# Attention scores from one folded query-key matrix, with the values in two banks and a new order of the work

**Profile.** How to read it: one execution, slowest core, us unless ns; L and a number is a source line. 1 busy time by engine, 2 the same in 40 slices (tenths; PEclk the granted TensorE clock), 3 DMA queues, 4 the chain that set the end, 5 groups by cost and what they waited for, 6 DMA issues and landing times.

```text
span 748.7 us, 12585 instructions
## 1 busy us (share of the span) xinstructions
PE 630.7 (84%) x3568; PEld 483.6 (65%) x3594; DVE 585.5 (78%) x1426; ACT 563.1 (75%) x1204; POOL 475.5 (64%) x689
## 2 busy tenths in 40 slices
PE   6759789868779999998999999999989999864452
PEld 1537567747467877786778787868777787642221
DVE  1857699665888788887989788988898888878663
ACT  2567587375878997997889898889888988774431
POOL 1571528645868596856586867675857784766733
PEclk9989899979989999999999999999999999996966
DMA  9969334601001002101210211121101012000100
GB/s 324 353 248 340 117 125 177 159 1 38 27 21 57 16 5 82 36 16 57 79 36 1 84 42 39 39 62 56 58 20 52 1 31 71 27 22 0 50 0 28
DMA packets 19843, 56.18 MB, mean 75 GB/s; under 512 B 2304, under 2 KB 4160, under 8 KB 19008
## 3 DMA queue, kind: packets, MB, share of 16 engines
q1 hardware_dynamic: 19488, 54.88, 21.9%
q10 hardware_dynamic: 288, 0.52, 0.2%
HBM read 51.06 MB, written 4.33 MB: 74 GB/s over the span
## 4 chain that ended last, share of the span: by engine, by line
PE 24%; DVE 9%; issue 8%; POOL 6%; ACT 4%; DMA 1%; POOLq 0%; DVEq 0%; SPq 0%; ACTq 0%
PE bank L1548 8%; PE bank L1611 5%; PE bank L1602 4%; PE bank L1528 2%; PE bank L1696 2%; POOL arena L709 2%; PE bank L1541 1%; PE bank L1711 1%; POOL arena L742 1%; DMA arena<-rows_d 1%; PE bank L1520 1%; DVE qu_am L1054 1%; DVE arena L1044 1%; DVE arena L1034 1%; DVE arena L1239 1%
## 5 line engine op out<-in xcount | busy, mean ns | idle before, releaser
L1602 PE MATMUL bank<-arena,w 128*128 128x256 f32 x512 | 121.0, 386 | 2.0 <-ACT arena L837 1.4
L1611 PE MATMUL bank<-arena,w 128*128 128x256 f32 x512 | 116.8, 382 | 4.1 <-ACT arena L872 4.1
L1602 PEld LDWEIGHTS bank<-arena,w 128*128 128x128 f32 x512 | 96.0, 192 | 18.7 <-ACT arena L837 2.8
L1611 PEld LDWEIGHTS bank<-arena,w 128*128 128x128 f32 x512 | 95.1, 190 | 18.3 <-ACT arena L872 6.4
L742 POOL TENSOR_TENSOR arena<-arena,rows 128x1024 f32<-128x1024 f32 x32 | 75.4, 2363 | 16.6 <-ACT arena L954 16.5
L1696 PE MATMUL bank<-tern_wm,arena 128*128 128x512 bf16 x230 | 65.8, 378 | 18.4 <-DVE arena L1239 8.9
L1528 PE MATMUL bank<-ident,arena 128*128 128x128 f32 x448 | 69.1, 284 | 9.2 <-ACT arena L924 3.1
L1548 PE MATMUL bank<-arena 128*128 128x256 f32 x256 | 63.9, 393 | 8.1 <-ACT arena L865 5.9
L709 POOL TENSOR_TENSOR arena<-arena,rows 128x512 f32<-128x512 f32 x48 | 60.3, 1276 | 16.2 <-DVE arena L1044 7.8
L1528 PEld LDWEIGHTS bank<-ident,arena 128*128 128x128 f32 x448 | 53.0, 145 | 24.9 <-DVE arena L1188 6.0
L1021 DVE BATCH_NORM_STATS2 ln_st<-arena 128x6 f32<-128x256 f32 x128 | 47.7, 414 | 22.1 <-DMA arena<-x_dram 12.2
(11 more groups left out here) (205 smaller groups left out, 1623.2 us busy)
## 6 DMA issues: line engine op xcount, KB each, us to landing
arena<-wa_dram SPq DMA_DIRECT2D x17, 768.0 KB, 6.0
arena<-rows_d SPq DMA_DIRECT2D x32, 384.0 KB, 3.8
arena<-x_dram SPq DMA_DIRECT2D x16, 256.0 KB, 3.6
arena<-rows_d SPq DMA_DIRECT2D x16, 256.0 KB, 4.2
out_dram<-arena SPq DMA_DIRECT2D x16, 256.0 KB, 4.3
arena<-Wc_dram SPq DMA_DIRECT2D x2, 1024.0 KB, 6.6
w<-W_dram SPq DMA_DIRECT2D x2, 1024.0 KB, 9.6
arena<-wm_dram SPq DMA_DIRECT2D x1, 2048.0 KB, 9.1
```

The costliest lines, as they stand in the source:

```text
L1602: last = te.matmul(bank[3 - q % 2][:, m * S:(m + 1) * S], w1[:, k, (2 * q + m) * P:(2 * q + m + 1) * P], h2T[:, k, :], start=k == 0, stop= ...
L1611: last = te.matmul(bank[3][:, c * S:(c + 1) * S], w2[:, k, c * P:(c + 1) * P], g[:, k, :], start=k == 0, stop=k == HC - 1)
```

**Timings so far.**

- median of three runs: 752.88 us
- the profiled execution: 750.71 us
- its span: 748.7 us
- mean granted TensorE clock: 0.951
- PE busy: 630.7 us (84%), 3568 instructions
- PEld busy: 483.6 us (65%)
- DVE busy: 585.5 us (78%), 1426 instructions
- ACT busy: 563.1 us (75%), 1204 instructions
- POOL busy: 475.5 us (64%)

**Task.**

```python
cond = concatenate([t, c]) @ Wc + bc
a1, g1, be1, a2, g2, be2 = split(cond, 6)
h = layernorm(x, ln1_g, ln1_b) * (1 + g1) + be1
Q = h @ Wq + bq
K = h @ Wk + bk
V = h @ Wv + bv
scores = einsum('bsd,btd->bst', Q, K) / sqrt(256)
x = x + a1 * (softmax(scores) @ V)
h = layernorm(x, ln2_g, ln2_b) * (1 + g2) + be2
x = x + a2 * gelu(gelu(h @ W1 + b1) @ W2 + b2)
# then L1: conditioning net of ternary layers ("ada"), a gated scan (i, f, g, o) and a gated MLP,
# each on activations rounded to 8-bit steps and weights rounded to -1, 0, 1
```

**Patch.** Wq times Wk transposed, divided by 16, is computed once on the chip and put in place of Wq. A batch then multiplies hT by this matrix, adds Wk bq / 16 as the bias, and takes the scores of the result against hT itself; the product with Wk and its copy are gone. The other bias term, h Wq bk / 16, is computed as a 257th column of Wv, and VectorE uses it with bq bk / 16 when it makes the bias of the exp. The two token blocks of v go to bank 0 and bank 1, each with a copy of its own; hT and v have two buffers instead of one, kT has none. `ORDER` is another list from its first line on (160 lines replaced). In its start the parts of the fold stand between the conditioning parts, and the first conditioning matmul (ada0) and the first q product wait for the end of the fold.

```diff
-load_cond0 load_cond2 load_cond3 load_x:0 load_cond1 load_g0 ada_c load_qkv vec2 load_wa2 cond_mm0 ln1_moments:0 cond_sb0
...
+cond_sb2 abs_wa0 cond_mm3 load_wa3 fold_T store_rows0 fold_q sum0 load_a0 cond_sb3 xn1T:0 load_a1 fold_k mean0 ada0_T
+round_wa1 fold_mm ada0_qT ln1_moments:1 tern_wa0 fold_m hT:0 abs_wa2 load_rows0:0 tern_wa1 fold_c vec2 ada0_mm abs_a0 q_mm:0
+ada0_y load_a3 v1_mm:0 ada1_z load_rows0:1 qT:0 xb:0 load_mlp ada1_sq v1:0 v0_mm:0 abs_wa3 ada1_r load_x:2 s_mm:0 v0:0 load_a2
...
-        wq, wk, wv = (sb(n, [P, C, D]) for n in ("wq", "wk", "wv"))
+        wq, wk = (sb(n, [P, C, D]) for n in ("wq", "wk"))
+        wv = sb("wv", [P, C, D + 1])
...
-        xb, xn1, hT, qT, kT, v, prob, probT = (take2(0, T, D) for _ in range(8))
+        xb, xn1, qT, prob, probT = (take2(0, T, D) for _ in range(5))
+        v = [take2(0, T, D + 1) for _ in range(2)]
+        hT = [take2(0, C, S) for _ in range(2)]
+        wqT, wkT = prob, probT
...
+            def fold_c(_):
+                act.wait_ge(s["fold_mm"], 4)
+                sc.activation(wv[:, :, D], bank[6][:, 2:4], ACT.Copy, scale=D ** -0.5)
+                sc.activation(folded[:, :], bank[6][:, 0:5], ACT.Copy, scale=D ** -0.5).then_inc(s["fold_sb"], 1)
+
+            def fold_out(j, out, k, scale):
+                def part(_):
+                    act.wait_ge(s["fold_mm"], j)
+                    sc.activation(out, bank[k][:, 0:out.shape[-1]], ACT.Copy, scale=scale).then_inc(s["fold_sb"], 1)
+                return part
...
-            def evac_k(b):
-                wait(dve, s["k_mm"], b)
-                wait(dve, s["s_mm"], b.back(1))
-                for c in range(C):
-                    last = ve.tensor_scalar(kT[:, c, :], bank[0][:, c * S:(c + 1) * S], bk[:, c:c + 1], None, ALU.add)
-                last.then_inc(s["kT_ready"], 1)
-
-            def evac_v(b):
-
-                wait(dve, s["v_mm"], b)
-                wait(dve, s["av_mm"], b.back(1))
-                wait_dma(dve, rows0_loaded, b)
-                ve.tensor_tensor(v, halves(1), rows0[b.p][:, 0, :].unsqueeze(1).broadcast_to([P, T, D]),
-                                 ALU.mult).then_inc(s["v_ready"], 1)
+            def evac_v(j):
+                def part(b):
+                    wait(dve, s["v1_mm" if j else "v_mm"], b)
+                    wait(dve, s["av_mm"], b.back(2))
+                    wait(dve, s["nbias_ready"], b.back(2), 3, 3)
+                    wait_dma(dve, rows0_loaded, b)
+                    if b.i < 2:
+                        dve.wait_ge(s["consts_built"], 7)
+                    ve.tensor_tensor(v[b.p][:, j, :], bank[1 - j][:, 0:D + 1], rows0[b.p][:, D:2 * D + 1], ALU.mult).then_inc(s["v_ready"], 1)
+                return part
...
-                wait(dve, s["nbias_ready"], b, 1, 2)
-                ve.tensor_scalar(nbias[:, :], smax[:, :], -(D ** -0.5), None, ALU.mult).then_inc(s["nbias_ready"], 1)
+
+            def row_bias(b):
+                wait(dve, s["v_ready"], b, 2, 2)
+                wait(dve, s["nbias_ready"], b, 1, 3)
+                ve.scalar_tensor_tensor(out=rmax[:, :], in0=smax[:, :], scalar=folded[:, 4:5], in1=v[b.p][:, :, D],
+                                        op0=ALU.add, op1=ALU.add).then_inc(s["nbias_ready"], 1)
+                wait(dve, s["nbias_ready"], b, 2, 3)
+                ve.scalar_tensor_tensor(out=nbias[:, :], in0=v[b.p][:, :, D], scalar=folded[:, 4:5], in1=rmax[:, :],
+                                        op0=ALU.add, op1=ALU.subtract).then_inc(s["nbias_ready"], 1)
...
-                feature_major(1, wq, hT, s["q_mm"])
-
-            def k_mm(b):
-                if b.i == 0:
-                    pe.wait_ge(s["qkv_loaded"], 48)
-                wait(pe, s["hT_ready"], b)
-                feature_major(0, wk, hT, s["k_mm"])
-
-            def v_mm(b):
-                wait(pe, s["qT_ready"], b)
-                token_major(1, hT, wv, C, s["v_mm"])
+                feature_major(1, wq, hT[b.p], s["q_mm"])
+
+            def v_mm(j):
+                def part(b):
+                    if b.i == 0:
+                        pe.wait_ge(s["fold_sb"], 5)
+                    if j:
+                        wait(pe, s["hT_ready"], b)
+                    else:
+                        wait(pe, s["qT_ready"], b)
+                        wait(pe, s["probT_ready"], b.back(1))
+                    for k in range(C):
+                        last = te.matmul(bank[1 - j][:, 0:D + 1], hT[b.p][:, k, j * P:(j + 1) * P], wv[:, k, :],
+                                         start=k == 0, stop=k == C - 1)
+                    last.then_inc(s["v1_mm" if j else "v_mm"], 1)
+                return part
+
+            def fold_T(_):
+                pe.wait_ge(s["consts_built"], 2)
+                pe.wait_ge(s["qkv_loaded"], 48)
+                for bk_, w in ((6, wq), (7, wk)):
+                    for a in range(C):
+                        for k in range(C):
+                            last = te.transpose(bank[bk_][:, a * D + k * P:a * D + (k + 1) * P], w[:, k, a * P:(a + 1) * P], ident[:, :])
+                    last.then_inc(s["fold_mm"], 1)
+
+            def fold_mm(_):
+                pe.wait_ge(s["fold_sb"], 3)
+                for m in range(C):
+                    for k in range(C):
+                        last = te.matmul(bank[1][:, m * D:(m + 1) * D], wqT[:, k, m * P:(m + 1) * P], wkT[:, k, :], start=k == 0, stop=k == C - 1)
+                last.then_inc(s["fold_mm"], 1)
+                for o, w, x in ((0, wkT, bq), (2, wqT, bk)):
+                    for m in range(C):
+                        for k in range(C):
+                            te.matmul(bank[6][:, o + m:o + m + 1], w[:, k, m * P:(m + 1) * P], x[:, k:k + 1], start=k == 0, stop=k == C - 1)
+                for k in range(C):
+                    last = te.matmul(bank[6][:, 4:5], ones[:, :], bqk[:, k:k + 1], start=k == 0, stop=k == C - 1)
+                last.then_inc(s["fold_mm"], 1)
 
             def s_mm(b):
                 wait(pe, s["qT_ready"], b)
-                wait(pe, s["kT_ready"], b)
-                token_major(0, qT, kT, C, s["s_mm"])
+                wait(pe, s["v_ready"], b, 1, 2)
+                token_major(0, qT, hT[b.p], C, s["s_mm"])
...
+                    if n == 0:
+                        pe.wait_ge(s["fold_sb"], 5)
```

More of the change, by code:

```diff
@@ L16 @@
[L16 to L20, removed]
@@ L49 @@
[L49 to L53, removed]
@@ new lines @@
+round_wa1 fold_mm ada0_qT ln1_moments:1 tern_wa0 fold_m hT:0 abs_wa2 load_rows0:0 tern_wa1 fold_c vec2 ada0_mm abs_a0 q_mm:0
+ada0_y load_a3 v1_mm:0 ada1_z load_rows0:1 qT:0 xb:0 load_mlp ada1_sq v1:0 v0_mm:0 abs_wa3 ada1_r load_x:2 s_mm:0 v0:0 load_a2
+ln1_rstd:1 ada1_q load_a7 load_a4 score_max:0 ada1_T ada1_qT nbias:0 sum1 mean1 ada1_mm round_wa2 exp:0 row_sums:0 probT_mm:0
+probT:0 round_wa3 ln1_norm:1 av_mm:0 x2:0 ada1_gate ln2_moments:0 xn1T:1 cond_T1 hT:1 ada1_y abs_a1 q_mm:1 ln2_rstd:0 cond_f1
@@ new lines @@
+abs_a2 load_a8 xb:1 ln2_norm:0 v1_mm:1 qT:1 xn2T:0 load_a9 v1:1 vec4 tern_wa2 h2T:0 s_mm:1 abs_a3 up0:0 ln1_moments:2 ada2_sq
+tern_wa3 ada2_r v0_mm:1 up1:0 ln1_rstd:2 g0:0 ada2_z load_a6 load_a10 up2:0 load_a5 g1:0 abs_a4 ada2_q up3:0 g2:0 load_a11
+load_rows0:2 score_max:1 load_x:3 ada2_T g3:0 load_g2 ada2_qT ada2_mm abs_a6 down0:0 ada2_y ada3_z abs_a7 abs_a5 ada3_sq
+abs_a9 ada3_r down1:0 abs_a8 abs_a10 ada3_q abs_a11 ada3_T ada3_qT vec5 v0:1 gelu2:0 sum4 nbias:1 ada3_mm gate2:0 mean4 back:0
@@ new lines @@
+round_b1 exp:1 ada3_y vec6 probT_mm:1 probT:1 round_b3 ln1_norm:2 av_mm:1 x3:0 ada4_sq ln1_moments:3 round_b5 row_sums:1 x2:1
+ln2_moments:1 xn1T:2 ada4_r hT:2 ln1_rstd:3 ada4_y abs_wi v1_mm:2 q_mm:2 ln2_rstd:1 ada5_sq ada5_z qT:2 ada5_r vec7 ln2_norm:1
+v0_mm:2 xb:2 abs_wf xn2T:1 v1:2 ada5_q h2T:1 s_mm:2 round_b0 up0:1 v0:2 round_b2 score_max:2 nbias:2 up1:1 tern_b0 exp:2
+load_b7 tern_b1 ada5_T load_b8 probT_mm:2 row_sums:2 ada5_qT g0:1 tern_b2 ada5_b0 g1:1 up2:1 load_b9 tern_b3 abs_wg load_x:4
@@ new lines @@
+tern_wg tern_wo v1:3 load_rows v0:3 up3:2 weight_steps ln3_moments:0 mx_a:0 ln3_rstd:0 s_mm:3 g2:2 mx_b:0 g3:2 load_rows0:5
+load_rows2:0 down0:2 score_max:3 load_rows1:1 nbias:3 tern_wm2 exp:3 z_i:0 negated_gn probT_mm:3 z_f:0 ln1_moments:4 down1:2
+probT:3 sq_a:0 am_i:0 z_g:0 ln3_moments:1 a_rstd:0 am_f:0 am_g:0 av_mm:3 ln3_rstd:1 scales_ifg:0 mx_a:1 round_i:0 mx_b:1
+round_f:0 qT_i:0 sum3 row_sums:3 z_i:1 mean3 x2:3 qT_f:0 ln1_rstd:4 ln2_moments:3 gelu2:2 int_i:0 gate2:2 ln2_rstd:3 round_g:0
@@ new lines @@
+ln1_moments:5 sq_m:0 fT_mm:1 z_m:0 q_mm:4 v1:4 mx_a:2 m_rstd:0 am_m:0 si:1 ln1_rstd:5 quant_m:0 qT:4 yg:1 fT:1 forget:1
+qTm_mm:0 sg:1 mx_b:2 int_m:0 sgg:1 ipT_mm:1 gates0:0 scan:1 val0:0 silu0:0 z_i:2 ln1_norm:5 u0:0 gates1:0 z_f:2 val1:0 silu1:0
+ob:1 u1:0 gates2:0 z_g:2 sq_so:1 am_i:2 val2:0 sq_u0:0 s_mm:4 am_f:2 so_rstd:1 am_g:2 silu2:0 z_u0:0 u2:0 gates3:0 vv:1
```

(104 more changed lines are left out.)

257 lines of the change are left out of this document (98 added, 159 removed).

**Forecast.** The prediction took TensorE to bound the kernel in its long middle. From 752.9 us it took 24 for the middle and 2 for the first batches and added 3 for the fold: about 730 us, between 718 and 746.

**After the run.** Faster: a run takes 4.6% less time than it did.

The kernel takes 718.12 us (median of 717.6, 718.0, 718.25 and 718.98), against 752.88 us before. The ratio to the kernel before is 0.9539, with a 95% interval of 0.9481 to 0.9598: some 35 us are gone, where 23 were forecast.

The account below looks back on a forecast made before the run.

Parts of the forecast that it names:

- The step that failed: Long middle, 300 to 500 us: PE, busy 95 to 97 of 100 us, sets the time; work leaving PE leaves the time.
- The sum for the middle: Some 12 of 16 batches pass through the saturated stretch, each losing 2.0 us of PE: 24 us off.
- as long as no other engine or chain steps into its place: Condition on the long middle's saving: PE's lost work leaves the time only if nothing else becomes the limit; no size given.
- packs these badly: Rival: new order packs exp and scores waits badly, PE idles 3 us more per batch, near 765 us; slower by over 1%: 0.06.
- The start: Kernel start: the fold delays ada0 and the first q product by an estimated 5 us, partly hidden; 3 us added.
- the first batches: First 60 us, where PE is idle for a third: removing the Wk product gives little back, 2 us off.
- The extra column: Values' product in each batch: one more column on four matmuls of 256, a four-hundredth of a product, nearly nothing.
- The pair of copies of v: DVE in each batch: a second v copy makes the pair a few tenths of a us dearer.

**Why the prediction was right in direction and wrong in what it summed.**

**The main cause.** The time fell because the product with Wk went and the list of the work (`ORDER`) was made anew, and it needed both. Four corners show it. With the old list and the product the kernel takes 752.9 us. Taking the product and its copy out of the old list gives 750.6 us. The new list with the product kept gives 745.1 us. The new list without the product gives 724.4 us, and with the two banks, the 257th column and the fold as well 718.1 us. By the ratios to the kernel before, run beside each, the single steps are worth 3 and 8 us; together they are worth 27.5, and the whole change 35.

| time in us | old list | new list |
|---|---|---|
| product with Wk kept | 752.9 | 745.1 |
| product taken out, hT in two buffers, rest as before | 750.6 | 724.4 |
| the whole change but the list, and the whole change | 764.3 | 718.1 |

**The step that failed.** The prediction took PE's 95 to 97 busy us of 100 in the long middle as the one bound, so that 2.0 us less PE a batch would leave the time. With the product taken out of the old list, the 11 steps from batch 4 to batch 15 (measured at one matmul group that each batch has once) took 402.8 us instead of 402.1, and PE's busy time between 300 and 500 us fell from 192 to 183 us without any effect: where the product had been, PE waited for ScalarE (0.43 and 0.59 us in one place). So something besides PE's work holds the old list at 36.6 us a step. PE's work was a limit too, since the new list with the product kept steps by 36.5 us. Two limits were nearly equally long, and both had to be shortened: the new list without the product steps by 35.1 us, the whole change by 34.6. There PE's work counts, as the prediction said: with the first product computed twice, the step went to 36.4 us and the time to 742.7 us.

The sum for the middle came out near: 24 us were forecast, and from batch 4 to batch 15 the change took 21.4 us, 1.9 us a step. That is luck, since it rests on a list that removed the other limit, and the prediction had no row that says it would. The clause "as long as no other engine or chain steps into its place" was the right one to check; the busy shares of 86 to 89 on DVE and ACT could not answer it. The 2.0 us a batch are also not what the product adds to a full engine: its row counts the overlap with the next matmul group, which starts 1.73 us after it (486.63 and 488.36 us in the kernel before).

The Trainium skill, in Perfetto Trace Analysis, section Identifying the Most-Contended Engine, says that the busy share of matmuls is not a good measure of how close a kernel is to its roofline. No run here measures that distance. What the runs show is narrower: at a share of 95 to 97% the product came out and the step stayed at 36.6 us, so the share did not tell what taking work out would bring.

**The list was put into the sum at nothing.** It was treated as something that could only go wrong ("packs these badly", 765 us). The new parts in the old list did take 764.3 us, but not by the road described, 3 us more in every batch: the step grew by 0.4 us, to 37.0, and 9.0 us were lost before batch 4. That agreement is luck. The list that came with the change did the opposite.

**The start was sized with the wrong sign.** The prediction added 3 us for the fold and took off 2 us for the first batches. Without the fold the kernel took 719.25 us against 718.12 with it, so the fold costs nothing that shows. The first conditioning matmul (ada0) did start 4.0 us later, but the layer behind it, which had waited 5.66 us for DVE, waited 0.75 us and started 2.4 us earlier. At batch 4 the kernel was 6.4 us ahead of the kernel before: PE was fuller there than the share of the first 60 us says (from 42.5 to 124 us it waited about 10 us before), and the products with Wk of batches 1 and 2 in that stretch, 1.9 and 3.3 us, left it. Whether the product or the list brought this is open. The new list with the product kept was 0.7 us ahead at batch 4, the old list without it 1.4 us, the new list without it 8.6 us; but the old list without the product and with shorter squares on ScalarE was 5.8 us ahead, at a mean granted clock of 0.96 from 200 us to batch 4 where the former had 0.85. So single profiles may differ here by some us with the clock.

**The end was not in the sum.** From batch 15 to the last instruction the change saves 3.7 us (100.1 to 96.4). With the new list at the old work that stretch takes 96.0 us, so the list can bring it without the rest. It does not always: with the new list, one copy of v and no product it takes 100.2 us. About 2 us of that are one VectorE instruction pair that took 2.70 us beside a GpSimd instruction of 2.40 us, where it takes 0.62 us in the kernel after.

**The extra column was priced rightly.** It was called nearly nothing (a 256th of the values' product, not the four-hundredth that was written). The values' matmuls have 34.9 us of busy time in two blocks and 31.0 in one, but that counts more overlap: between batch 4 and batch 15, where the next group follows without a gap, it starts 0.87 us after a block of four records, and 1.73 us after the one block of eight before. The column adds some 0.02 us a batch. The pair of copies of v was priced well too (13.2 us against 10.9).

**Open.** What holds the old list at 36.6 us a step was not found. Without the product it held that step with a copy less on VectorE, with one row load a batch earlier (36.5 us), and with 214 ns less in 96 instructions of ScalarE. Several chains of nearly one length, or one that none of these touched, would both fit. One difference between the lists shows in every trace, and no run tested it: VectorE instructions that take far longer beside an instruction of GpSimd. One place in the kernel before:

```profile
573.57 2.36 POOL L742 TENSOR_TENSOR arena<-arena,rows 128x1024 f32<-128x1024 f32 x1
573.67 2.27 DVE L1074 TENSOR_TENSOR qa_dq<-qa_dx,qa_rw 128x6 f32<-128x6 f32 x1
...
576.08 1.09 ACT L933 ACTIVATE arena<-arena,round_col,qa_qs 128x256 f32<-128x256 f32 x2 [1.97 <-DVE qa_qs L1075]
```

The median of that VectorE step is 0.17 us; here it ends with GpSimd's instruction, and ScalarE waits 1.97 us behind it. Between batch 4 and batch 15 the five kernels with the old list have 23 to 27 VectorE instructions that take over 0.3 us more than their median, 25 to 28 us in all; the five with the new list have 10 to 13, 8 to 14 us. All of them run beside a GpSimd instruction and end with it or up to 0.6 us behind it. That the new list keeps these two engines apart could be what shortens its step, but this is argued and not shown.

**What to carry to other kernels.**

When every engine walks a fixed list, work taken from the busiest engine may pay only if the list is packed again for it: here the list made for one load had another limit just as long as that load. Before a saving is priced at its full busy time, leave the work out in the old order and look whether the step of a batch moves; the start of one matmul group at two batches, far apart, is a ruler that costs two rows. Price a matmul group by the distance from its start to the next group's start, not by its busy row. Work put into a stretch where the engine waits, as the fold here, can cost nothing, and its delay is to be followed to the next wait, not added.

**What the runs showed of the hardware that was not expected.**

ScalarE's square with its sum takes 415 ns over 256 columns and 201 ns over 2, so about half of it is a price that the narrower tile did not save. A VectorE step on 2 columns (the bias of the exp in the kernel before) took between 169 and 1645 ns, with a median of 325; the longest ran beside a GpSimd instruction and ended 0.02 us after it. The two dependent steps that replaced it have medians of 221 and 220 ns. A full PE can be one of two limits of the same length: a product with a row of 31.9 us left the old list, PE's whole busy time fell by 17.2 us, and the time moved by 0.4%.
